# Half of the softmax shifts on GpSimd, and the feed-forward product evicted by ScalarE alone

## What was changed

Of the four shifts of a unit, ScalarE keeps the first two. GpSimd makes the other two in one tensor_tensor (mask plus maxima, both broadcast), for the unit two ahead, at the head of its slot, in front of the low half; TensorE waits for it before the third head of the transposed scores. For the feed-forward product ScalarE now evicts the bank in fp32 to `act32` with the ReLU, and copies that to the high half; VectorE no longer evicts it and only makes the low half.

```diff
--- before.py
+++ after.py
@@ -63,6 +63,7 @@
 NCH = E * CAP // P
 HOT = 256
 EPS = 1e-5
+HA = 2
 WS = 16.0
 LOADS_A, LOADS_C = 7 * 16, 5 * 16
 STACK_Q, STACK_K = 4 * 16, 8 * 16
@@ -228,7 +229,7 @@
     r_sum, r_hi, r_lo = sem("r_sum"), sem("r_hi"), sem("r_lo")
     st_out = sem("st_out")
     st_q, st_k = sem("st_q"), sem("st_k")
-    shifted = sem("shifted")
+    shifted, shifted_p = sem("shifted"), sem("shifted_p")
     s_ready, mx, st_ready, p_exp, p_lo, pv = sem("s_ready"), sem("mx"), sem("st_ready"), sem("p_exp"), sem("p_lo"), sem("pv")
     o_rec, o_free, o_ctx = sem("o_rec"), sem("o_free"), sem("o_ctx")
     c_stat, c_mvs, c_ves, c_rstd, c_xn = sem("c_stat"), sem("c_mvs"), sem("c_ves"), sem("c_rstd"), sem("c_xn")
@@ -524,9 +525,20 @@
                                     bass.IndirectOffsetOnAxis(ap=e_idx[:, e, ch:ch + 1].bitcast(U32), axis=0)
                                     ).then_inc(m_x[e % 2], 16)
 
+        def shifts(i, u):
+
+            pool.wait_ge(mx, i * UNITS + u + 1)
+            wait(pool, st_ready, i * UNITS + u - 1)
+            nc.gpsimd.tensor_tensor(shift[:, u % 2, HA:4, :], mask_ts[:, :].unsqueeze(1).broadcast_to([P, 4 - HA, T]),
+                                    negm[:, u % 4, HA:4].unsqueeze(2).broadcast_to([P, 4 - HA, T]), ALU.add).then_inc(shifted_p, 1)
+
         def step(n, par, ga, gn, gc, la, lc, A, B, C, prep):
             b, c = n - 1, n - 2
             for s in range(SLOTS):
+                if B and s < SLOTS - AHEAD:
+                    shifts(b, s + AHEAD)
+                for u in first_units(A, s) if s >= SLOTS - AHEAD else ():
+                    shifts(n, u)
                 if B:
 
                     pool.wait_ge(p_exp, b * UNITS + s + 1)
@@ -576,6 +588,7 @@
                     expert_rows(s // (CAP // P), s % (CAP // P))
 
         inv_std(a_mv, a_ve, a_rs, a_mvs, a_ves, a_rstd, 0)
+        pool.wait_ge(s_init, 2)
         walk(pool, step)
 
         rows = out[0:MB].rearrange("b t d -> (b t) d")
@@ -628,7 +641,7 @@
 
                 act.wait_ge(mx, i * UNITS + u + 1)
                 wait(act, st_ready, i * UNITS + u - 1)
-                for h in range(4):
+                for h in range(HA):
                     last = nc.scalar.activation(shift[:, u % 2, h, :], mask_ts[:, :], ACT.Identity, bias=negm[:, u % 4, h:h + 1])
                 last.then_inc(shifted, 1)
 
@@ -678,7 +691,10 @@
                     else:
                         if j == 0:
                             act.wait_ge(s_bias_c, lc * 3 + 3)
-                        nc.scalar.activation(hid[:, 0, j, :], bank[:, :], ACT.Relu, bias=b1c[:, j:j + 1]).then_inc(c_hi, 1)
+                        wait(act, c_lo, c * KF + max(j - 1, 0))
+                        nc.scalar.activation(act32[:, j % 2, :], bank[:, :], ACT.Relu, bias=b1c[:, j:j + 1]).then_inc(c_free, 1)
+                        act.wait_ge(c_free, uc(c, False) + k + 1)
+                        nc.scalar.activation(hid[:, 0, j, :], act32[:, j % 2, :], ACT.Copy).then_inc(c_hi, 1)
 
                 if prep == "x" and s == X_SLOT:
                     split_hi(0, 0, e_raw2_0)
@@ -758,6 +774,8 @@
                 wait(pe, p_exp, b * UNITS + u - 1)
                 for h in range(4):
                     p = 2 * quad + h // 2
+                    if h == HA:
+                        pe.wait_ge(shifted_p, b * UNITS + u + 1)
                     mm(dst[:, h, :], shift[:, u % 2, h, :], ident16[:], start=True, stop=False)
                     last = mm(dst[:, h, :], ks[:, pb, p, h % 2, tok(bb)], qs[:, pb, p, tok(bb)], start=False, stop=True)
                 last.then_inc(st_ready, 1)
@@ -1167,18 +1185,17 @@
                             dve.wait_ge(s_row1, c * GB + 2 * j + 2)
                         residual(bank, gc, j, WS * WS if C == "t" else WS)
                         continue
+                    if kind == "f1":
+                        continue
                     order = k + 1 if k < 2 else k - 1
                     dve.wait_ge(c_hi, hc(c, C != "t") + order)
                     if kind == "ct":
                         V.tensor_tensor(cxt[:, j, 1, :], bank[:, :], cxt[:, j, 0, :], ALU.subtract).then_inc(c_free, 1)
                     elif kind == "t":
                         V.tensor_tensor(c_xt[:, j, 1, :], bank[:, :], c_xt[:, j, 0, :], ALU.subtract).then_inc(c_free, 1)
-                    else:
-                        wait(dve, c_lo, c * KF + max(j - 1, 0))
-                        V.tensor_scalar(act32[:, j % 2, :], bank[:, :], b1c[:, j:j + 1], 0.0, ALU.add, ALU.max).then_inc(c_free, 1)
                 for k, kind, j in c_uses(C, s):
                     if kind == "f1":
-                        dve.wait_ge(c_free, UC + k + 1)
+                        dve.wait_ge(c_hi, hc(c, False) + k - 1)
                         V.tensor_tensor(hid[:, 1, j, :], act32[:, j % 2, :], hid[:, 0, j, :], ALU.subtract).then_inc(c_lo, 1)
                 if C in ("t", "e") and s in (LN_C_SLOT - 1, LN_C_SLOT):
                     j = s - (LN_C_SLOT - 1)
```

## What the kernel has to compute

```python
B, T, D, H, L = 32, 128, 256, 16, 4
x = tok_emb[idx] + pos_emb[:t]
for l in range(L):
    h = layernorm(x, ln1_w[l], ln1_b[l])
    q, k, v = h @ wq[l], h @ wk[l], h @ wv[l]          # 16 heads of 16
    scores = einsum('bthd,bshd->bhts', q, k) * D ** -0.5
    attn = softmax(where(causal_mask, scores, -inf))
    x = x + (attn @ v) @ w_proj[l] + b_proj[l]
    h2 = layernorm(x, ln2_w[l], ln2_b[l])
    x = x + relu(h2 @ w1[l] + b1[l]) @ w2[l] + b2[l]   # 256 -> 1024 -> 256
h = x + rotary_attention(layernorm(x))                 # again 16 heads of 16
h = h + expert_ffn(layernorm(h))                       # 8 experts of 512 gathered rows
```

## Where the time went without the edit

| | |
|---|---|
| time, median of 3 (lowest to highest) | 2623.27 us (2620.54 to 2633.33) |
| profiled execution: time / span | 2627.18 us / 2625.3 us |
| TensorE matmul busy | 2267.7 us (86%) |
| VectorE busy | 1884.9 us (72%) |
| ScalarE busy | 1669.8 us (64%) |
| GpSimd busy | 1281.3 us (49%) |
| mean granted TensorE clock | 0.957 of full speed |
| attention units | 640, the last low half starts at 2375.6 us |

### Its profile

How to read it: one execution, slowest core, us unless ns; L and a number is a source line. 1 busy time by engine, 2 the same in 40 slices (tenths; PEclk the granted TensorE clock), 3 DMA queues, 4 the chain that set the end, 5 groups by cost and what they waited for, 6 DMA issues and landing times.

```text
span 2625.3 us, 66440 instructions
## 1 busy us (share of the span) xinstructions
PE 2267.7 (86%) x22224; PEld 1663.7 (63%) x22224; DVE 1884.9 (72%) x3691; ACT 1669.8 (64%) x4110; POOL 1281.3 (49%) x1533
## 2 busy tenths in 40 slices
PE   2799999999899999898899989999888676778996
PEld 1576667766676676676667666777666444555764
DVE  3777777777777777877777777777778766664653
ACT  0576767656676766666676757667666556676652
POOL 5355545444454544454554445545444444684443
PEclk8899999999999999999999999999999888888998
DMA  6332332224223332422223433222222244343431
GB/s 156 65 86 57 75 64 53 50 54 98 51 50 68 70 60 49 103 50 50 50 58 62 73 66 62 51 50 50 49 49 50 65 95 94 54 99 129 153 124 43
DMA packets 174595, 186.30 MB, mean 71 GB/s; under 512 B 38160, under 2 KB 146576, under 8 KB 174224
## 3 DMA queue, kind: packets, MB, share of 16 engines
q1 hardware_dynamic: 167056, 164.77, 30.2%
q0 software_dynamic: 7168, 16.92, 2.2%
HBM read 129.20 MB, written 52.43 MB: 69 GB/s over the span
## 4 chain that ended last, share of the span: by engine, by line
PE 55%; DVE 16%; issue 11%; DMA 6%; ACT 5%; POOL 5%; SPq 1%; DVEq 1%; POOLq 0%; ACTq 0%
PE ps_c L884 14%; PE ps_c L893 12%; PE ps_a L809 4%; PE ps_a L790 4%; PE ps_st L762 3%; DMA out_dram<-ks,e_idx 3%; PE ps_st L761 3%; PE ps_s L747 3%; PE ps_s L750 3%; DVE negm L1087 2%; PE ps_c L831 2%; DVE c_x L1009 2%; ACT shift L632 2%; DVE x L1210 1%; PE ps_c L820 1%
## 5 line engine op out<-in xcount | busy, mean ns | idle before, releaser
L535 POOL TENSOR_TENSOR pr_lo<-pr 128x512 f16<-128x512 f32 x640 | 695.7, 1087 | 1059.7 <-ACT pr L661 1032.3
L632 ACT ACTIVATE shift<-mask_ts,negm 128x128 bf16<-128x128 bf16 x2560 | 812.1, 391 | 180.2 <-DVE negm L1087 180.1
L1087 DVE TENSOR_REDUCE negm<-ps_s 128x4 f32<-128x512 f32 x640 | 437.5, 684 | 209.7 <-PE ps_s L750 209.3
L661 ACT ACTIVATE pr<-ps_st 128x512 f32<-128x512 f32 x640 | 372.0, 581 | 138.2 <-PE ps_st L762 138.1
L884 PE MATMUL ps_c<-c_xt,w1s 128*128 128x512 f16 x1728 | 402.2, 383 | 28.2 <-DVE c_xt L1175 24.4
L761 PE MATMUL ps_st<-ident,shift 128*128 128x128 bf16 x2560 | 370.0, 225 | 29.0 <-ACT shift L632 29.0
L762 PE MATMUL ps_st<-qs,ks 128*128 128x128 f16 x2560 | 370.5, 225 | 6.2 <-issue 6.1
L893 PE MATMUL ps_c<-w2s,hid 128*128 128x256 f16 x3072 | 356.1, 272 | 0.2
L893 PEld LDWEIGHTS ps_c<-w2s,hid 128*128 128x128 f16 x3072 | 290.6, 98 | 33.9
L761 PEld LDWEIGHTS ps_st<-ident,shift 128*128 128x128 bf16 x2560 | 257.4, 101 | 73.0 <-ACT shift L632 33.6
L747 PE MATMUL ps_s<-mask_ts,ident 128*128 128x512 bf16 x640 | 254.6, 398 | 44.4 <-DMA ks<-stack_d 37.5
(11 more groups left out here) (133 smaller groups left out, 3649.3 us busy)
## 6 DMA issues: line engine op xcount, KB each, us to landing
stack_d<-qk_hl SPq DMA_DIRECT2D x80, 512.0 KB
qs<-stack_d SPq DMA_DIRECT2D x160, 256.0 KB, 5.0
ks<-stack_d SPq DMA_DIRECT2D x320, 128.0 KB
raw_f<-in_L_tok_w_dram SPq DMA_DIRECT2D x8, 1024.0 KB, 6.1
raw_f<-in_L_ffn_W_dram SPq DMA_DIRECT2D x8, 1024.0 KB, 5.5
pr<-in_L_ffn_W_dram SPq DMA_DIRECT2D x7, 1024.0 KB
out_dram<-x SPq DMA_DIRECT2D x8, 512.0 KB, 5.9
tokens_d<-c_x SPq DMA_DIRECT2D x4, 512.0 KB, 5.2
```

The costliest lines, as they stand in the source:

```text
L535: nc.gpsimd.tensor_tensor(pr_lo[:, s % 4].rearrange("p h t -> p (h t)"), flat, hi_view(flat), ALU.subtract).then_inc(p_lo, 1)
L632: last = nc.scalar.activation(shift[:, u % 2, h, :], mask_ts[:, :], ACT.Identity, bias=negm[:, u % 4, h:h + 1])
L661: nc.scalar.activation(pr[:, s % 4], ps_st[s % 2][:], ACT.Exp, scale=SCORE).then_inc(p_exp, 1)
L1087: V.tensor_reduce(negm[:, u % 4, :], ps_s[u % 2][:], AX_X, ALU.max, negate=True).then_inc(mx, 1)
```

## Measured

Run time went up by 1.1%.

The kernel takes 2653.18 us (median of 4 runs, 2651.29 to 2659.89) against 2622.6 us (4 runs, 2620.54 to 2633.33): ratio 1.0113, 95% interval 1.008 to 1.0146. It is about 30 us slower. The profiled execution took 2654.55 us, its span is 2652.7 us.

What follows compares the result with a forecast made beforehand. The prediction took TensorE, busy 86% of the span, as the bound, so only its waits could be won. Gains of 21 us against losses of 17 us gave about -4 us: 2619 us, range 2600 to 2642.

Steps and rivals of the forecast that it cites:

- the term for these slots: Loss in the two instances with 32 gathers: 0.3 to 0.6 us more in some 20 slots, costing 8 us.
- The price of a shift: GpSimd's added 128x256 operation: 0.6 to 0.73 us each, some 400 us of busy time on an engine busy 49%.
- no gap longer than 0.16 us: GpSimd in the two instances with 32 gathers: no longer gap, the ground for charging 8 us there.
- the low half would start 0.2 to 0.3 us later: Loss on GpSimd, read from slot 1: the shift comes first and delays the low half, 9 us over 32 instances.
- The 0.2 us at each first feed-forward matmul: Gain on TensorE's 0.80 us wait for the input's low half: perhaps 0.2 us goes, 6 us over 32 instances.
- The 10 us at shifts in the rotary instances: Gain on TensorE's 24.1 us of waits for shifts in 36 places: a third to a half goes, 10 us.
- The 5 us where weights are prepared: Gain in the four instances that prepare weights, where VectorE is crowded: about 5 us.
- The strongest way to the other side: GpSimd's shift takes 1 us or more, or slows VectorE; context and normalisation 1 us late per instance: 2655 us; slower: 0.23.

## Looking back

### Why the prediction was wrong

It forecast 2619 us, 2600 to 2642, most likely no difference; the time was 2653.18 us, 1.13% slower (0.8% to 1.46%).

**The main cause: where GpSimd also issues gathers, the shift lengthened the slots by nearly its whole length.** These are 40 slots of the last three attention instances, each with a gather issued by GpSimd (mostly 0.96 to 1.36 us). They took 124.5 us before and 144.1 us after, on average 0.49 us more for each; the longer stretch that holds them grew from 139.9 to 160.7 us, of 27.4 us between the two traced spans. With the shifts of only these three instances given back to ScalarE the longer stretch took 137.3 us, and the kernel 2627.91 us, 25 us less than the changed one (22 by the ratios 1.0113 and 1.003). With the low half first, the same edit was worth 16 us (ratio 1.0048 to 0.9988).

**The step that failed is the term for these slots.** The prediction had "0.3 to 0.6 us in some 20 slots", 8 us, and it was 19.6 us. The price of a shift was right, the number of slots was not: it took half of the slots with gathers to be unaffected and left out the instance with the 8 row gathers. It also said that GpSimd has no gap longer than 0.16 us in the two instances with 32 gathers. That is so in their second halves only, up to the last slot. In the first halves GpSimd waited up to 3.5 us for an exponential (19.6 us in all over the 40 slots), and there the shift was not free either: GpSimd now waits for the row maxima in front of it (18.8 us in all), so the waits took up next to nothing. An idle time in front of a new operation is room for it only if the operation's own input is there.

**The second cause: the place of the shift in the slot.** The prediction said that the low half would start 0.2 to 0.3 us later for a shift in front of it, 9 us in all. The direction was right and the size low: in the slot it was read from, the low half started 0.91 us behind its exponential, where it was 0.16 us. TensorE's wait for the contexts behind it grew from 25.4 to 38.1 us, and fell to 26.4 us when the low half was put first; that edit gained 18.5 us in the changed kernel, and about 11 us where the last three instances kept their shifts on ScalarE (ratio 1.003 to 0.9988). The shift does more than take 0.6 us: it waits for row maxima two units ahead, and so holds back a low half whose exponential is ready. With the low half first the waits for contexts and for low halves fell by 19 us, those for shifts rose by 18 us, and others fell by 16 us; how the last hang on the order was not traced.

**The expected gains hardly came.** The 0.2 us at each first feed-forward matmul: TensorE's wait there was 24.4 us and is 25.0 us, since that matmul waits for VectorE's low half, which ScalarE's earlier end did not bring forward. The 10 us at shifts in the rotary instances: the waits for a shift were 24.1 us and are 9.3 us for ScalarE's half plus 21.4 us for GpSimd's; the wait changed its name. The 5 us where weights are prepared: three of these steps, from one layer normalisation of GpSimd to the next, took 200.7 us together before and 201.4 us after. With the new eviction alone they took 196.2 us, so VectorE's relief was worth something there (in one trace each), and the split of the shifts took it back. With the low half first and the last three instances on ScalarE, both engines are relieved as planned over 93% of the units, and the ratio is 0.9988 (0.9973 to 1.0003): next to nothing is left as a gain.

**Shared memory access was rightly named as a danger and wrongly left out of the sum.** The strongest way to the other side was put at 2655 us: a shift of 1 us or more, or VectorE slowed by sharing. That the time came within 2 us of it is chance, since the mechanism fits only in part. The shift takes 0.62 us, inside the price of 0.6 to 0.73. But VectorE's normalisation went from 563 to 657 ns a row group, and TensorE's wait for it from 10.0 to 19.6 us. One such place before,

```profile
1263.22 2.10 DVE L1009 TENSOR_SCALAR c_x<-x,c_mv,c_rs 128x256 f32 x4 [0.17 <-POOL c_rs L510]
1265.38 1.09 PE L836 MATMUL ps_c<-cst,c_x 128*128 128x128 f32 x8 [0.32 <-DVE c_x L1009]
```

and after, with GpSimd's shift at 1266.00 beside it:

```profile
1266.06 2.39 DVE L1027 TENSOR_SCALAR c_x<-x,c_mv,c_rs 128x256 f32 x4 [0.17 <-POOL c_rs L511]
1268.51 1.09 PE L854 MATMUL ps_c<-cst,c_x 128*128 128x128 f32 x8 [0.61 <-DVE c_x L1027]
```

The four row groups take 0.29 us longer, and TensorE waits 0.29 us longer. Over the whole kernel its wait for the normalised rows is 9.9 us with the new eviction alone and 18.3 to 21.1 us in every kernel that split the shifts, wherever the shift stood, so it comes with the split, and it is some 9 us. The Trainium skill, page "SBUF — State Buffer", section "Who interferes with whom", says that a VectorE instruction with two SBUF inputs contends with a GpSimd instruction that reads SBUF, that one in a mode that uses both ports contends with GpSimd, and that one with at most one SBUF input outside those modes does not. By that rule the trace agrees: the low half of the hidden layer, with two SBUF inputs, went from 699 to 882 ns (728 with the new eviction alone), while the row maxima, read from PSUM, stayed at 684 and 683 ns. Whether the normalisation runs in such a two-port mode no run shows.

**What stays open.** The new eviction alone gave a ratio of 1.0021 (1.0011 to 1.0032); its one trace does not show where the 6 us are. And it is not neutral beside the split: without it the split costs 60 us and not 30. In that kernel VectorE has three operations on each feed-forward tile's way out, runs without a gap in one feed-forward slot (4.40 us from one row maximum to the next, 3.69 before the change) and delivers the maxima late to GpSimd. But TensorE's listed waits are only some 12 us longer than in the changed kernel (368 and 356 us), so that this is the whole reason is argued and not shown.

### What to carry to other kernels

An engine that is half idle on average may set the pace in one stretch: before giving it a recurring operation, find the stretch where its queue is densest, and charge the whole length of the operation for every slot there, also for slots with a wait, unless the operation can run during that wait. An operation that waits for something ahead of time belongs behind the work that is already due, not in front of it. And a wait that names an engine does not shrink when half of that engine's work goes elsewhere, unless the other half arrives earlier too.

### What the runs showed of the hardware

GpSimd and VectorE slow each other, both ways: GpSimd by up to 2 us at once, VectorE by 1.4 us. In the changed kernel, beside VectorE's split of a weight tile:

```profile
2381.20 2.60 POOL L532 TENSOR_TENSOR shift<-mask_ts,negm 128x256 bf16<-128x256 bf16 x1
...
2384.96 2.84 POOL L524 DMA_INDIRECT a_x<-tokens_d,e_idx  x1 [0.16 <-issue]
```

```profile
2380.77 2.57 DVE L1031 SCALAR_TENSOR_TENSOR w1s<-raw_f,w1s 128x2048 f16<-128x2048 f32 x1
2383.26 3.69 DVE L1031 SCALAR_TENSOR_TENSOR w2s<-hid,w2s 128x2048 f16<-128x2048 f32 x1
```

GpSimd's shift, 0.62 us on average, took 2.60 us and ended 0.46 us behind VectorE's first instruction. The issue of a gather, 0.97 us in the slots ahead, took 2.84 us; it began within VectorE's second instruction and ended 0.85 us behind it. That second one took 3.69 us, where it took 2.28 us in the kernel before. The issue of a gather was held up in the kernel before too: 2.84 us, from 2359.31, beside a weight split of VectorE that took 3.23 us.
